# A fused transformer block: another order of work at the start of the cross attention, and ten products into an unread bank in the routing

## What was changed

At the start: `x` and the identity are loaded first; 34 products of a matrix of ones stand in front of TensorE's work; the queries are made before values and keys; keys of group 0 come behind the queries of group 0, those of group 1 behind the last queries; the values of groups 0 to 2 and the keys of group 2 are made between the scores of group 0. The queries are stacked by GpSimd, group 0, then group 1 (which waits for the stacked keys of group 0), then groups 2 and 3 together. The square root's and the exponential's tables are called for early. In the routing: five float32 products of the identity with `x` into bank 7, which nothing there reads, behind the gate's logits, and five behind the ranks.

```diff
 CB = KB // P
 U = G * CB
 RING = 8
+WARM = 34
 SP = 3
 
 
@@ -128,6 +129,7 @@
         with ExitStack() as ctx:
             ks = sb(ctx, "k_stack", [P, 2, HG, KB], F32R)
             khl = sb(ctx, "k_split", [P, 2, KB], F32R)
+            early = sb(ctx, "early", [P, 2])
             vb = sb(ctx, "v", [P, CB, G, P])
             ch = [sb(ctx, f"ctx_h{i}", [P, NK, KB], F32R) for i in range(2)]
             cl_at = next_place(nc)
@@ -143,9 +145,10 @@
             k_stacked = [sem(ctx, f"k_stacked{g}") for g in range(G)]
 
             names = ("x_in", "ctx0_in", "wv_in", "wk_in", "wq_in_q_out", "small_in", "consts", "w_high", "w_low",
-                     "q_done", "q_copied", "q_split", "q_stacked_pool", "q_stacked_first")
+                     "q_done", "q_copied", "q_split", "q_stacked_pool", "q_stacked_first",
+                     "q_stacked_second", "ident_in")
             (x_in, ctx0_in, wv_in, wk_in, wq_in_q_out, small_in, consts, w_high, w_low,
-             q_done, q_copied, q_split, q_stacked_pool, q_stacked_first) = \
+             q_done, q_copied, q_split, q_stacked_pool, q_stacked_first, q_stacked_second, ident_in) = \
                 [sem(ctx, n) for n in names]
 
             size = 4 * G * T
@@ -159,7 +162,7 @@
             craw = [at(f"ctx_raw{i}", [P, NK, KB], cl_at + i * 4 * NK * KB) for i in range(2)]
             wv_raw, wk_raw = [at(n, [P, NK, C], dacc_at + i * size) for i, n in enumerate(("wv_raw", "wk_raw"))]
             oacc_at = s.oacc_at
-            qh, ql = [[at(f"{n}{i}", [P, 2, T], place + j * size // 2, F32R) for i, place in enumerate((pr_at, oacc_at))]
+            qh, ql = [[at(f"{n}{i}", [P, 2, T], place + j * size // 2, F32R) for i, place in enumerate((pr_at + 4 * size, oacc_at))]
                       for j, n in enumerate(("qh", "ql"))]
             SD = 16 * 2 * HG
 
@@ -173,7 +176,7 @@
 
                 def v_bank(m):
 
-                    return bank(ps, 6 if isinstance(m, int) and m < 2 else 7)
+                    return bank(ps, 6 if isinstance(m, int) and m in (0, 2) else 7)
 
                 def v_place(par, c, g):
 
@@ -185,32 +188,32 @@
                     pool.tensor_tensor(cl[par][:, k, :], craw[par][:, k, :], ch[par][:, k, :].bitcast(F32),
                                        ALU.subtract).then_inc(cl_done, 1)
 
-                def stack_q(eng, g, halves, done):
-
-                    eng.wait_ge(q_split, g + 2)
+                def stack(eng, b, g):
+
+
+                    m = b * G + g
+                    eng.wait_ge(kl_kept, m + 1)
+                    if not (isinstance(m, int) and m < 2):
+
+                        eng.wait_ge(sb_ready, m * CB - CB)
                     for j in range(HG):
-                        for half in halves:
-                            src = (qh, ql)[half][g // 2][D * j:D * j + D, :, :].bitcast(F32)
-                            eng.dma_start(qs[64 * half:64 * half + 64, j, g:g + 2, :].bitcast(F32)
+                        for half in range(2):
+                            eng.dma_start(ks[64 * half:64 * half + 64, g % 2, j, :].bitcast(F32),
+                                          k_halves(m)[D * j:D * j + D, :, :].bitcast(F32)).then_inc(k_stacked[g], 16)
+
+                def stack_q(eng, g, n, done):
+
+                    eng.wait_ge(q_split, g + n)
+                    for j in range(HG):
+                        for half in range(2):
+                            src = (qh, ql)[half][g // 2][D * j:D * j + D, g % 2:g % 2 + n, :].bitcast(F32)
+                            eng.dma_start(qs[64 * half:64 * half + 64, j, g:g + n, :].bitcast(F32)
                                           .rearrange("p g t -> p (g t)"),
-                                          src.rearrange("p g t -> p (g t)").unsqueeze(1).broadcast_to([D, 2, 2 * T]))\
+                                          src.rearrange("p g t -> p (g t)").unsqueeze(1).broadcast_to([D, 2, n * T]))\
                                .then_inc(done, 16)
 
                 @block.sync
                 def _(sp):
-                    def stack(b, g):
-
-
-                        m = b * G + g
-                        sp.wait_ge(kl_kept, m + 1)
-                        if not (isinstance(m, int) and m < 2):
-
-                            sp.wait_ge(sb_ready, m * CB - CB)
-                        for j in range(HG):
-                            for half in range(2):
-                                sp.dma_start(ks[64 * half:64 * half + 64, g % 2, j, :].bitcast(F32),
-                                             k_halves(m)[D * j:D * j + D, :, :].bitcast(F32)).then_inc(k_stacked[g], 16)
-
                     def load(b, par):
 
                         sp.wait_ge(k_made, b * G - G)
@@ -218,31 +221,29 @@
                         sp.dma_start(craw[par], src).then_inc(ctx_loaded, 16)
 
                     rows = "(k p) n -> p k n"
+                    sp.dma_start(x, d["x"].rearrange("(t p) c -> p t c", p=P)).then_inc(x_in, 16)
+                    sp.dma_start(s.ident[:, :], d["ident"]).then_inc(ident_in, 16)
                     sp.dma_start(craw[0], ctxT[:, :, 0:KB]).then_inc(ctx0_in, 16)
+                    sp.dma_start(wk_raw, d["Wk"].rearrange(rows, p=P)).then_inc(wk_in, 16)
+                    sp.dma_start(wq, d["Wq"].rearrange(rows, p=P)).then_inc(wq_in_q_out, 16)
+                    sp.dma_start(s.cols[:, :], d["cols"]).then_inc(small_in, 16)
                     sp.dma_start(wv_raw, d["Wv"].rearrange(rows, p=P)).then_inc(wv_in, 16)
-                    sp.dma_start(wk_raw, d["Wk"].rearrange(rows, p=P)).then_inc(wk_in, 16)
-                    sp.dma_start(x, d["x"].rearrange("(t p) c -> p t c", p=P)).then_inc(x_in, 16)
-                    sp.dma_start(s.ident[:, :], d["ident"]).then_inc(small_in, 16)
-                    sp.dma_start(s.cols[:, :], d["cols"]).then_inc(small_in, 16)
-                    sp.dma_start(wq, d["Wq"].rearrange(rows, p=P)).then_inc(wq_in_q_out, 16)
                     sp.dma_start(craw[1], ctxT[:, :, KB:2 * KB]).then_inc(ctx_loaded, 16)
-                    stack(0, 0)
-                    stack(0, 1)
-
-                    stack_q(sp, 0, (0, 1), q_stacked_first)
+                    stack(sp, 0, 0)
+                    stack(sp, 0, 1)
                     sp.wait_ge(q_split, G)
                     sp.dma_start(d["qT_d"].rearrange("(g p) n -> p g n", p=P), qf[:, :, :]).then_inc(wq_in_q_out, 16)
 
                     def blocks(it, last=False):
                         for par in range(2):
                             b = it * 2 + par
-                            stack(b, 2)
-                            stack(b, 3)
+                            stack(sp, b, 2)
+                            stack(sp, b, 3)
                             if not last:
                                 load(b + 2, par)
                             if not (last and par == 1):
-                                stack(b + 1, 0)
-                                stack(b + 1, 1)
+                                stack(sp, b + 1, 0)
+                                stack(sp, b + 1, 1)
 
                     blocks(0)
                     with sp.Fori(1, NB // 2 - 1) as it:
@@ -254,12 +255,16 @@
                 @block.gpsimd
                 def _(pool):
                     pool.memset(s.eps[:, :], EPS).then_inc(consts, 1)
-                    pool.memset(s.ones[:, :], 1.0)
+                    pool.memset(s.ones[:, :], 1.0).then_inc(consts, 1)
+                    pool.wait_ge(s.ln.xn_done, NT)
                     for k in range(NK):
                         ctx_low(pool, 0, 0, k)
+                    stack_q(pool, 0, 1, q_stacked_first)
+                    pool.wait_ge(k_stacked[0], SD)
+                    stack_q(pool, 1, 1, q_stacked_second)
+                    stack_q(pool, 2, 2, q_stacked_pool)
                     for k in range(NK):
                         ctx_low(pool, 1, 1, k)
-                    stack_q(pool, 2, (0, 1), q_stacked_pool)
 
                     def blocks(it, last=False):
                         for par in range(2):
@@ -282,9 +287,12 @@
 
                                 pe.wait_ge(cl_done, b * NK + NK)
                             m = b * G + g
-                            if isinstance(m, int) and m < 2:
-                                if m:
-                                    pe.wait_ge(v_kept if kind == "v" else kl_kept, m)
+                            if isinstance(m, int) and m < 3:
+
+                                done, n = {"v0": (None, 0), "v1": (kl_kept, 2), "v2": (v_kept, 1),
+                                           "k0": (None, 0), "k1": (kl_kept, 1), "k2": (v_kept, 2)}[f"{kind}{m}"]
+                                if n:
+                                    pe.wait_ge(done, n)
                             elif kind == "v":
 
                                 pe.wait_ge(kl_kept, m)
@@ -334,7 +342,7 @@
                     def group_weighted(b, par, g):
 
                         if isinstance(b, int) and b * G + g == 0:
```

(92 more changed lines are left out.)

## The computation

```python
x = x + cross_attention(layernorm(x), ctx)     # 16 heads of 32; q = xn@Wq+bq, k = ctx@Wk+bk, v = ctx@Wv+bv
                                               # softmax(q k^T / sqrt(32)) v, then @ Wo + bo
x = x + self_attention(layernorm(x))           # 16 heads, causal, ALiBi bias
x = x + ffn(layernorm(x))                      # routed over 8 experts:

scores = softmax(x @ gate_w + gate_b)          # (512, 8)
topk_s, topk_i = top_k(scores, 2)
wf = dispatch of the two scores                # (512, 8)
for i in range(8):                             # the last expert chosen by a token gives its output
    h = relu((x * wf[:, i:i+1]) @ w1[i] + b1[i])
    out = where(wf[:, i:i+1] > 0, h @ w2[i] + b2[i], out)
```

## Where the time went without the edit

| what | us |
|---|---|
| time, median of 3 | 1182.76 |
| the profiled execution: its own time | 1183.99 |
| its span | 1182.3 |
| PE busy, share of the span | 1104.5 (93%) |
| DVE busy | 957.1 (81%) |
| ACT busy | 808.2 (68%) |
| first context block landed (first ctx_h cast starts) | 6.00 |
| `x` issued / landed after | 2.48 / 10.5 |
| first product of TensorE | 12.07 |
| turning of `x` (16 products of 128 columns) starts | 22.86 |
| stacking of queries issued, groups 0 and 1, first / last | 35.20 / 42.37 |
| first scores of group 1 | 60.67 |
| gate's logits start / ranks start | 934.74 / 948.39 |
| first product of the experts' loop | 965.31 |

### One profiled run, no edit

One profiled execution on the slowest core, in us unless ns is written; L12 is line 12 of the kernel. 1 busy time (PEld: TensorE's weight loads), 2 busy tenths in 40 slices (PEclk: granted clock), 3 DMA queues, 4 the chain that ended last, 5 costly groups with the idle time before them and its releaser, 6 DMA issues. The chain is left out here.

```text
span 1182.3 us, 17376 instructions
## 1 busy us (share of the span) xinstructions
PE 1104.5 (93%) x6005; PEld 730.9 (62%) x6005; DVE 957.1 (81%) x701; ACT 808.2 (68%) x923; POOL 236.7 (20%) x189
## 2 busy tenths in 40 slices
PE   5699999999999999999999999986999469999997
PEld 3366656565656666665656565632766458888885
DVE  3389898989889898989898998987335558888886
ACT  4278777777878787777778787754345317777775
POOL 2101201101011011010110110002520124444553
PEclk9899999999999999999999999998999569999999
DMA  7843444343534434444435343328750659999991
GB/s 230 194 124 87 126 107 104 102 110 97 130 81 123 115 89 122 109 100 104 106 98 133 77 127 86 93 48 256 129 130 1 246 225 352 379 347 359 352 354 57
DMA packets 73017, 183.58 MB, mean 155 GB/s; under 512 B 13867, under 2 KB 14891, under 8 KB 64190
## 3 DMA queue, kind: packets, MB, share of 16 engines
q1 hardware_dynamic: 68400, 170.16, 48.5%
q0 software_dynamic: 4576, 12.91, 4.1%
HBM read 101.07 MB, written 5.41 MB: 90 GB/s over the span
## 5 line engine op out<-in xcount | busy, mean ns | idle before, releaser
L549 DVE TENSOR_TENSOR den_acc<-den_acc,probs 128x2048 f32<-128x2048 f32 x220 | 512.5, 2329 | 72.5 <-ACT probs L427 65.3
L427 ACT ACTIVATE probs<-psum 128x1024 f32<-128x1024 f32 x448 | 425.2, 1037 | 181.4 <-PE psum L322 181.4
L322 PE MATMUL psum<-wide,k_stack 128*128 128x512 f32 x1024 | 305.7, 400 | 12.5 <-issue 10.4
L322 PEld LDWEIGHTS psum<-wide,k_stack 128*128 128x128 f32 x1024 | 187.2, 189 | 106.6 <-issue 63.2
L185 POOL TENSOR_TENSOR ctx_l<-ctx_raw,ctx_h 128x512 fp32r<-128x512 f32 x48 | 91.6, 1923 | 595.2 <-ACT ctx_h L431 595.2
L329 PE MATMUL psum<-probs,v 128*32 128x512 f32 x1792 | 205.3, 596 | 0.1
L1704 DVE TENSOR_TENSOR wsplit_l<-w,wsplit_h 128x2048 fp32r<-128x2048 f32 x68 | 154.3, 2287 | 5.7 <-ACT wsplit_h L1700 5.2
L1700 ACT CAST wsplit_h<-w 128x2048 fp32r<-128x2048 f32 x68 | 129.7, 1911 | 15.8 <-PE psum L2036 15.8
L329 PEld LDWEIGHTS psum<-probs,v 128*32 128x32 f32 x1792 | 51.8, 109 | 118.7 <-issue 118.2
L300 PE MATMUL psum<-wv_h,ctx_h 128*128 128x512 f32 x192 | 76.5, 398 | 13.1 <-DVE wv_l L511 12.1
L303 PE MATMUL psum<-ctx_h,wk_h 128*128 128x512 f32 x192 | 80.4, 419 | 0.0
(11 more groups left out here) (243 smaller groups left out, 1425.6 us busy)
## 6 DMA issues: line engine op xcount, KB each, us to landing
w<-in_w SPq DMA_DIRECT2D x68, 1024.0 KB, 7.2
k_stack<-k_split SPq DMA_DIRECT2D x504, 128.0 KB, 2.7
ctx_raw<-in_ctxT SPq DMA_DIRECT2D x16, 768.0 KB, 4.7
q_stack_s<-qh_s SPq DMA_DIRECT2D x8, 256.0 KB, 5.9
k_stack_s<-khl_s POOLq DMA_DIRECT2D x8, 256.0 KB, 7.1
x_in<-in_x SPq DMA_DIRECT2D x1, 1024.0 KB, 10.5
wq<-in_Wq SPq DMA_DIRECT2D x1, 1024.0 KB, 11.1
k_stack<-k_split_second SPq DMA_DIRECT2D x8, 128.0 KB, 2.7
```

The lines of the kernel that those rows point to most:

```text
L322: last = pe.matmul(sbank(2 * (q % SP) + j), ks[:, g % 2, 2 * pair + j, c * P:c * P + P], qs[:, 2 * pair + j, g, :], start=True, stop=True)
L427: act.activation(pr[i % RING][:, 2 * pair:2 * pair + 2, :], ps[:, at * 1024:at * 1024 + 1024], ACT.Exp).then_inc((ea_done, eb_done)[pair], 1)
L549: dve.tensor_tensor(dacc[:, g, :, :], dacc[:, g, :, :], pr[i % RING][:, :, :], ALU.add).then_inc(den_added, 1)
```

## Timing with the edit

Run time stayed within half a per cent, up by 0.31%.

The changed kernel takes 1186.51 us (median), where the kernel before takes 1182.71 us in the runs beside it: 0.31% slower, ratio 1.0031, 95% interval 1.0022 to 1.0041. The profiled execution has a span of 1186.4 us against 1182.3 us. Busy time of TensorE rose from 1104.5 to 1125.6 us, though only 44 products were added (34 of ones, ten in the routing).

The account below looks back on a forecast made before the run. The prediction took TensorE to set the pace wherever it has work, through when its scores begin and its clock in the routing. 1182.8 - 12 (start) - 5 (routing) = 1165.8 us; predicted 1166 us, between 1160 and 1174 us.

Parts of the forecast that it names:

- The first scores begin about 16 us earlier, net 12 us: Start: first scores at about 34 us instead of 50.50 us, 16.4 us earlier; net 14 us, less 2 us for risks.
- 4.1 us of value products: Start: values of groups 0 and 1, now made between the first scores, give back 4.1 us.
- the half-rate stretch at the first scores: Start: about 4 us at half clock at the first scores would go, 1.9 us gained.
- That the products of ones keep the clock up for the queries: Start: turned `x` estimated at 16 us, then queries in 13.97 us; slow warming products until 15.6 us were a risk.
- such an idle stretch: Start: TensorE may idle between turning `x` and the queries; 2 us taken off for this or slow warming products.
- The routing gives 6 us, say 5: Routing: ten added products raise the half clock; ranks, gathering and experts' first products save 6 us, counted as 5 us.
- The experts' first products: Routing's end: at half rate for 4 us before; if the clock holds, they save 1.9 us.
- The gathering: Routing: the gathering of 6.74 us saves 3.4 us if the clock holds.
- The ranks: Routing: the ranks save 0.7 us if the clock holds after the first five products.
- The strongest way to slower: Start and routing: ones fail to raise the clock, stacks land late, routing's first five stay slow: about 1186 us; slower 0.03.
- late stacks: Start, part of the slower case: stacks issued by GpSimd land 12 us late and stop groups 1 and 2.
- the first five of the routing: Routing, part of the slower case: the first five products stay at 1.7 us and delay the ranks by 1.8 us.

## Afterwards

### Why the prediction was wrong

The prediction was 1166 us, 17 us faster: 12 us from the start, 5 us from the routing, and the rest of the kernel as it was. The time was 1186.51 us, 3.8 us slower (0.31%, interval 0.22% to 0.41%).

**The main cause of the slowdown is a displacement in memory that the prediction left out.** The change allocates 8 bytes for its early table calls ahead of the values and the context's halves. This alone, put into the kernel before, made it 0.47% slower (0.30% to 0.64%), about 5.6 us; the whole change with those 8 bytes inside another buffer took 1181.18 us, 5.3 us less than with them. The mechanism as far as it is shown: the nine products that make the values of a group take 395 to 396 ns in the mean instead of 389 to 390 ns, six of its nine key products 3 to 6 ns more and its score products 2 ns more, on an engine that never idles there; a block of four groups lasts 46.94 us instead of 46.50 us, and from block 1 to the last block this adds 5.93 us. The step that failed here is a term put at nothing without a reason: the sum adds up start and routing only, and so holds the rate of the attention loop fixed. The allocation was one line of the diff, and the loop is over half the kernel's time. Why the place matters is open, and so is whether it is that of the values or of the context's halves: displacements of 32 and 64 bytes cost the same, and the same 8 bytes behind the context's halves cost nothing (ratio 1.0006, 0.9989 to 1.0022).

The displacement decides the sign, but it is not the largest error. Of the 20.5 us between forecast and measured time about 13 lie in the start, 5 to 6 in the displacement and 3 in the routing; taken one by one, they add up to a little more.

**"The first scores begin about 16 us earlier, net 12 us": the start was nearly right, the gain was not there.** The first scores came at 36.76 us for 34 us forecast, 13.7 us earlier than before. The step that failed is the one behind it, that those 13.7 us stay won but for 4.1 us of value products. The trace had said when the first group is ready; the prediction asked of the second group only whether its inputs were made, not when they had landed. Its eight key transfers landed after a median of 9.3 us instead of 2.7 us, because GpSimd had put 2 MB of queries for groups 2 and 3, needed by nobody yet, into the same DMA engines. TensorE waited 9.85 us and resumed at half clock, so the half-rate stretch at the first scores, which was to go, came back at those of the second group. Another 2.24 us went to a wait for VectorE, which now splits the weights of the values last. With the 4.1 us of value products moved behind the first scores, the second group began at 61.41 us instead of 60.33 us, and the kernel was 1.6 us late in block 1. With GpSimd made to wait for those keys (and nothing displaced in either kernel) group 1 began at 53.25 us instead of 61.84 us, the keys landed after 4.5 us, and the kernel took 1175.86 us instead of 1181.18 us. So GpSimd's early queries are the cause of most of the delay; the rest, 4.5 us to landing instead of 2.7 us, was not tried. It did not give back everything: the queries then met the keys of group 2, which TensorE waited for 2.67 us.

The Trainium skill, "DMA: Bandwidth & Descriptors", section "Queues, rings and completion order", says that each DMA engine takes turns, a packet at a time, between the queues that have work for it. By that rule a transfer issued on the sync queue shares the engines with those of GpSimd instead of passing them. The trace agrees: at a DMA share of 0.92 the keys landed after 9.3 us and the queries after 9.2 and 10.0 us (medians).

**That the products of ones keep the clock up for the queries: half right.** They began at half rate, were at full rate from 5 us on, took 9.47 us for 34, and the turning of `x` followed at once, at full rate. But TensorE then stood idle for 3.46 us for the copies of the turned `x`, two of which VectorE began only at 14.51 us, behind a split of weights of 1.82 us. The granted clock fell from 0.97 (12.5 to 15 us) to 0.50 (15 to 17.5 us), and the first four query products took 6.55 us, where four at full rate take 3.5 us. The prediction had such an idle stretch as a possibility, at 2 us; the slow products cost about 3 us, and the first scores came 2.8 us behind the forecast.

**"The routing gives 6 us, say 5": the sign was right, the size was not.** The ten products alone gave 0.17% (0.06% to 0.28%), 2.0 us. Two terms were mis-sized. The experts' first products were counted at 1.9 us saved, and nothing was: they took 4.65, 4.64, 3.06 and 3.03 us in four executions without the ten products, and 4.65, 4.65, 3.07 and 3.05 us in four with them. The gathering was counted at 3.4 us saved, from one execution that took 6.74 us. Without the ten products it took 6.74, 6.60, 5.39 and 5.34 us, with them 3.84 us three times and 5.47 us once, which is 1.8 us less in the mean. The ranks saved 0.6 us for 0.7 us forecast. A stage in which the clock is changing differed between executions of like kernels by 1.4 us or more, nearly as much as the change is worth.

The account by the ratios: +5.6 us displacement, -2.0 us routing, and about +1.1 us from the start (the delay in block 1 in the one trace of the kernel with the order changed and nothing displaced), +4.7 us together, for 3.8 us measured (interval 2.6 to 4.8 us). The start by itself was not measured alone.

The strongest way to slower that the prediction named (1186 us) has the measured time but not its reason. Of its three parts only late stacks came true, and it was the stacked keys of the sync queue that came late, held up by GpSimd's queries. The products of ones did raise the clock, and the first five of the routing took 1.2 us each and did not delay the ranks.

### What to carry to other kernels

Read the allocations in a diff like the operations: in a loop bound by TensorE for nearly 700 us, 2 to 6 ns on most of its products add up to 6 us. A scratch tensor cost nothing behind the operands of the hot products or inside a buffer that is not yet in use. Which place is fast is known here only by trying. When a first wait is shortened, follow the next two or three consumers to the landing of their inputs; early transfers that nobody waits for can delay the ones that are waited for, also when another engine issued them, as here (9.3 us to landing instead of 4.5 us). Price a stage in which the clock changes from several executions, not from one.

### What was not expected of the hardware

- The same product of 128x512 on the same data took 390 ns or 396 ns in the mean, depending on where its context operand or the values beside it lay. The Trainium skill, "TensorE: Matmul & The Clock Gate", section "Wait — 56ns, not 53.3ns?", gives 215.7 ns from start to start for products of 512 columns at full clock. The traces here differ: 226 to 229 ns between the starts of value products in the loop of the kernel before (single ones at 248.74, 248.97 and 249.20 us), 231 to 234 ns with the change, so a rate that depends on the place.
- One addition of VectorE that takes 2.29 us lasted longer while GpSimd was issuing its transfers and splitting the context:

```profile
44.56 9.95 DVE L578 TENSOR_TENSOR den_acc<-den_acc,probs 128x2048 f32<-128x2048 f32 x2 [3.20 <-ACT probs L453]
```

  Two additions took 9.95 us, the first of them 7.55 us, where two took 4.69 us in the kernel before. TensorE was waiting for a DMA at the end of it, so it cost nothing here. GpSimd's work as the reason fits another trace: in the kernel where GpSimd had to wait for the keys of group 1, and issued nothing between 42.5 and 49.7 us, the additions at 46.42 and 49.56 us took 2.29 us each, the second while GpSimd issued again, and only the one at 54.84 us, beside GpSimd's split of the context, took 4.97 us. So the split fits as the reason better than the issues. It was not tried by itself.
